# Four of eight x groups split in rows and turned by DMA instead of TensorE, with the key loads and the first value split moved

## The edit

x groups 0 to 3 are split into halves as they lie, 128 rows by 4 x 512, by one ScalarE and one VectorE instruction each, and one DMA transpose per group turns both halves. Groups 4 to 7 are turned by TensorE as before. The keys of each group are loaded later and scanned three groups behind; a second buffer holds one group of scanned values. The first value group is split right behind the first four keys. More banks serve the turning of keys 8 to 11. The first score chunks are evicted later, two of them at once at times, and the first checks of adj move with them.

```diff
-            for k in range(NG):
-                turn_x(k)
-                if k:
-                    query_products(k - 1)
+            for k in range(NG - 1):
+                if k >= 2 and k + 2 < NG:
+                    turn_x(k + 2)
+                query_products(k)
...
+            def turn_rows(k):
+                sp.wait_ge(early_hi, k + 1)
+                sp.wait_ge(early_lo, k + 1)
+                if k == 0:
+                    sp.wait_ge(weight_evacuated, DB + 2)
+                sp.dma_start_transpose(hT_rows[k].rearrange("p h s a n -> p (h s a) n"),
+                                       hhl[k].rearrange("p h s d -> p (h s d)")).then_inc(h_turned[k], 16)
...
+            load_x_group(0)
+            sp.dma_start(wm_s, wm.rearrange("(a p) d -> p a d", p=P)).then_inc(wvm_in, 16)
+            load_x_group(1)
+            sp.dma_start(wv_s, wv.rearrange("(a p) d -> p a d", p=P)).then_inc(wvm_in, 16)
+            sp.dma_start(bm_b, bm.rearrange("(a d) -> a d", a=1).to_broadcast([P, D])).then_inc(wvm_in, 16)
+            load_value_scan(0)
+            turn_rows(0)
+            load_keys(0)
+            load_value_scan(1)
+            load_x_group(2)
+            turn_rows(1)
+            load_value_scan(2)
+            load_x_group(3)
+            load_keys(2)
+            turn_rows(2)
+            sp.wait_ge(value_scanned, 2)
+            load_keys(1)
+            for k in range(NG - 3):
...
+                load_value_scan(k + 3)
+                if k == 0:
+                    turn_rows(3)
+                store_queries(k)
...
+            def upper_rows(k):
+                act.wait_ge(xn_made, GT * k + GT)
+                if k == 3:
+                    act.wait_ge(h_turned[0], 16)
+                act.activation(hhl[k][:, 0], xg[k % 2], ACT.Relu).then_inc(early_hi, 1)
...
+            def lower_rows(k):
+                dve.wait_ge(early_hi, k + 1)
+                dve.scalar_tensor_tensor(hhl[k][:, 1], xg[k % 2], 0.0, hhl[k][:, 0], ALU.max, ALU.subtract).then_inc(early_lo, 1)
...
             layernorm((0, 0))
             norm_scales((0, 0))
-            scans(0)
+            layernorm((0, 1))
+            norm_scales((0, 1))
+            lower_rows(0)
...
             act.wait_ge(scales_made, 2)
             act.wait_ge(q_product, DB * (NG - 1))
             upper_keys(range(GT))
+            split_upper(0)
             for o in range(DB):
                 query(NG - 1, o)
             upper_keys(range(GT, 2 * GT))
-            split_upper(0)
...
+        EVICT_IN = {3: (0, 1), 4: (2, 3), 5: (4,), 6: (5, 6), 7: (7,)}
```

More of the change, by code:

```diff
@@ L44 @@
 EARLY = 14
+DMA_TURNED = 4
 KB = 1024
@@ L132, in program @@
         xg = [rows32(R, 8 * n) for n in range(2)]
-        hT = [view(r, kb, 8, F16).rearrange("p (h a n) -> p h a n", h=2, a=DB) for r, kb in ((KR, 0), (R, 16))]
+        hhl = [rows16(VR, kb) for kb in (24, 32, 40, 24)]
+        hT_rows = [turned16(r, kb) for r, kb in ((KR, 0), (R, 16), (VR, 56), (VR, 48))]
+        hT = [view(r, kb, 8, F16).rearrange("p (h a n) -> p h a n", h=2, a=DB) for r, kb in ((R, 16), (KR, 0), (KR, 8), (R, 16))]
         mhl = view(R, 24, 8, F16).rearrange("p (a h d) -> p a h d", a=DB, h=2)
@@ L145, in program @@
         value_split = [rows16(r, kb) for r, kb in
-                       ((R, 16), (R, 32), (R, 32), (R, 32), (R, 32), (VR, 40), (R, 32), (R, 32))]
-        value_T = [turned16(R, kb) for kb in (40, 16, 48)]
+                       ((R, 0), (R, 16), (R, 32), (R, 32), (R, 32), (VR, 40), (R, 32), (R, 32))]
+        value_T = [turned16(R, kb) for kb in (40, 48)]
         tt = [view(R, 16 * n, 16, F32) for n in range(2)]
         phl = view(R, 32, 8, F16).rearrange("p (b h m) -> p b h m", b=2, h=2)
-        pT = [view(R, kb, 4, F16).rearrange("p (k n) -> p k n", n=P) for kb in (40, 44, 48, 52)]
+        pT = [view(R, kb, 4, F16).rearrange("p (k n) -> p k n", n=P) for kb in (48, 52, 40, 44)]
         b1_b = view(R, 56, 2, F32)
@@ L233, in program @@
         x_loaded = [sem(f"x_loaded{b}") for b in range(2)]
-        key_loaded = [sem(f"key_loaded{b}") for b in range(2)]
-        vscan_in, key_scanned, value_scanned, value_bounded = [sem(n) for n in (
-            "vscan_in", "key_scanned", "value_scanned", "value_bounded")]
+        key_loaded = [sem(f"key_loaded{g}") for g in range(NG)]
+        vscan_in = [sem(f"vscan_in{b}") for b in range(2)]
+        key_scanned, value_scanned, value_bounded = [sem(n) for n in ("key_scanned", "value_scanned", "value_bounded")]
+        early_hi, early_lo = sem("early_hi"), sem("early_lo")
+        h_turned = [sem(f"h_turned{g}") for g in range(DMA_TURNED)]
         var_made, std_made, xn_made, h_hi, h_lo, r_made = [sem(n) for n in (
@@ L244, in program @@
         value_loaded = [sem(f"value_loaded{b}") for b in range(4)]
-        value_turned = [sem(f"value_turned{b}") for b in range(3)]
+        value_turned = [sem(f"value_turned{b}") for b in range(2)]
         split_hi, split_lo, value_product, value_hi, value_lo = [sem(n) for n in (
@@ L292, in key_bank, with key_bank_user @@
         def key_bank(t):
-            return bank(t if t < 2 * GT else GT + t % 2)
+            return bank(t if t < 2 * GT else GT + t % (GT if t < 3 * GT else 2))
+        def key_bank_user(t):
+            return t - GT if t < 3 * GT + 2 else t - 2
         def value_bank(v):
@@ L318, in wait_split_free @@
             if g == 0:
+                eng.wait_ge(hT_made, GT * (NG - 1 - DMA_TURNED))
+            elif g == 1:
                 eng.wait_ge(q_product, DB * NG)
-            elif g == 1:
+            elif g == 2:
                 eng.wait_ge(q_stored[1], 16 * NG // 2)
@@ L324, in wait_split_free @@
             else:
-                before = 4 if g == 6 else g - 1
-                eng.wait_ge(value_turned[TURNED_TO[before]], value_turnings(before))
+                former = 4 if g == 6 else g - 1
+                eng.wait_ge(value_turned[TURNED_TO[former]], value_turnings(former))
         def turned_count(t, m):
@@ L363, in _, with load_x_group, load_keys, load_value_scan @@
                     sp.dma_start(bcol[:, n, :], v.rearrange("(a p) -> p a", p=P)).then_inc(bias_in, 16)
[L364 to L373, removed]
-                if k:
[L375 to L380, removed]
+            def load_x_group(k):
+                if 2 <= k < DMA_TURNED + 2:
+                    sp.wait_ge(early_lo, k - 1)
+                elif k >= 2:
+                    sp.wait_ge(hT_made, GT * (k - 1 - DMA_TURNED))
+                wait_from(sp, r_made, k - 1)
+                sp.dma_start(xg[k % 2], group_rows(x, k)).then_inc(x_loaded[k % 2], 16)
+            def load_keys(k):
+                sp.dma_start(key32[:, k * GT:(k + 1) * GT, :], group_rows(key, k)).then_inc(key_loaded[k], 16)
+            def load_value_scan(k):
+                wait_from(sp, value_scanned, k if k != 2 else 1) if k != 1 else None
+                sp.dma_start(value_scan[k == 1], group_rows(value, k)).then_inc(vscan_in[k == 1], 16)
+            def turn_rows(k):
[5 more added lines that the diff above has]
+                                       hhl[k].rearrange("p h s d -> p (h s d)")).then_inc(h_turned[k], 16)
             def store_queries(k):
@@ L386, in store_queries @@
                              qst[k % 2].rearrange("p s h a n -> p s (h a n)")).then_inc(q_stored[k % 2], 16)
-            for k in range(NG):
-                group_loads(k)
-                if k >= 3:
-                    store_queries(k - 3)
+            load_x_group(0)
[16 more added lines that the diff above has]
+            for k in range(NG - 3):
+                if k + 4 < NG:
+                    load_x_group(k + 4)
+                if k == 1:
+                    sp.wait_ge(h_turned[3], 16)
+                    load_keys(3)
+                if k == 2:
+                    load_keys(4)
+                if k == 3:
+                    load_keys(5)
+                    sp.wait_ge(q_product, 3 * DB)
+                    load_keys(7)
+                if k == 4:
+                    sp.wait_ge(q_product, 4 * DB)
+                    load_keys(6)
+                load_value_scan(k + 3)
+                if k == 0:
+                    turn_rows(3)
+                store_queries(k)
             def load_values(g):
@@ L426, in _ @@
             store_queries(NG - 1)
-            turn_values(0)
+            sp.wait_ge(r_made, NG)
+            sp.wait_ge(hT_made, (NG - DMA_TURNED) * GT)
+            sp.wait_ge(value_turned[TURNED_TO[0]], 16)
+            sp.dma_start(tt[0], adj[rows(0), :]).then_inc(adj_in[0], 16)
+            turn_values(1)
             load_values(2)
-            turn_values(1)
-            load_values(3)
             keep_adj(0, 0)
@@ L434, in _ @@
             turn_values(2)
+            load_values(3)
+            keep_adj(0, 2)
+            sp.wait_ge(value_product, 2 * GT)
+            turn_values(3)
+            sp.wait_ge(value_turned[TURNED_TO[1]], 16)
```

(130 more changed lines are left out.)

54 lines of the change are left out of this document (23 added, 31 removed).

## The computation

```python
h = relu(layernorm(x))                       # x: 4096 x 512, float32
q = h @ Wq.T + bq;  k = key @ Wk.T + bk;  v = value @ Wv.T + bv
scores = (q @ k.T) / 64 * adj                # adj: 4096 x 4096, zeros and ones
scores = where(abs(scores) < 1e-5, -1e9, scores)
x = x + (softmax(scores) @ v) @ Wm.T + bm
h = relu(layernorm(x))
x = x + adj @ (h @ weight) + bias
```

## Where the time went without the edit

| | before |
|---|---|
| median of 3 runs | 2093.1 us (2092.26 to 2095.46) |
| the profiled execution, its time | 2091.03 us |
| the profiled execution, its span | 2089.2 us |
| TensorE (PE) busy | 2053.7 us, 98% |
| VectorE (DVE) busy | 1454.2 us, 70% |
| ScalarE (ACT) busy | 863.4 us, 41% |
| GpSimd (POOL) busy | 143.0 us, 7% |
| DMA, share of 16 engines | 57.1% |

### Profiler output for the unedited kernel

One profiled execution on the slowest core, in us unless ns is written; L12 is line 12 of the kernel. 1 busy time (PEld: TensorE's weight loads), 2 busy tenths in 40 slices (PEclk: granted clock), 3 DMA queues, 4 the chain that ended last, 5 costly groups with the idle time before them and its releaser, 6 DMA issues.

```text
span 2089.2 us, 29340 instructions
## 1 busy us (share of the span) xinstructions
PE 2053.7 (98%) x11281; PEld 1121.2 (54%) x11281; DVE 1454.2 (70%) x2137; ACT 863.4 (41%) x1082; POOL 143.0 (7%) x104
## 2 busy tenths in 40 slices
PE   8898999999999999999999999999999999999999
PEld 4444444444444444444444444444444478888888
DVE  4885567877787778777877887778785764444443
ACT  3795445455445545544554455445543420000000
POOL 0241000000000000000000000000000101111110
PEclk9899999999999999999999999999999999999999
DMA  6766746656645664566456546654666445455541
GB/s 206 266 231 181 204 97 165 183 134 170 191 133 141 169 187 133 148 170 177 136 153 169 170 136 162 174 156 136 166 167 179 133 92 131 121 134 132 135 120 40
DMA packets 545330, 325.25 MB, mean 156 GB/s; under 512 B 472832, under 2 KB 472832, under 8 KB 541184
## 3 DMA queue, kind: packets, MB, share of 16 engines
q1 hardware_dynamic: 545280, 324.59, 57.1%
HBM read 139.99 MB, written 67.11 MB: 99 GB/s over the span
## 4 chain that ended last, share of the span: by engine, by line
PE 92%; DVE 3%; ACT 3%; DMA 1%; issue 1%; SPq 0%; ACTq 0%
PE ps L808 32%; PE ps L819 31%; PE ps L895 19%; PE ps L872 4%; PE ps L799 3%; PE ps L738 1%; PE ps L669 1%; ACT work_region L956 1%; DVE work_region L1243 1%; DMA work_region<-work_region 1%; PE ps L765 0%; DVE stats L1220 0%; DMA work_region<-in_L_gnn_value_dram 0%; ACT work_region L1034 0%; ACT work_region L995 0%
## 5 line engine op out<-in xcount | busy, mean ns | idle before, releaser
L819 PE MATMUL ps<-key_region,work_region 128*128 128x512 f16 x3072 | 671.5, 379 | 0.0
L808 PE MATMUL ps<-value_region,work_region 128*128 128x512 f16 x3072 | 668.1, 379 | 2.7 <-DMA work_region<-work_region 2.7
L808 PEld LDWEIGHTS ps<-value_region,work_region 128*128 128x128 f16 x3072 | 300.6, 98 | 365.3 <-issue 3.2
L819 PEld LDWEIGHTS ps<-key_region,work_region 128*128 128x128 f16 x3072 | 300.8, 98 | 363.0 <-issue 1.4
L1427 DVE SCALAR_TENSOR_TENSOR work_region<-ps,r_s,work_region 128x512 f32<-128x512 f32 x256 | 190.5, 749 | 159.3 <-PE ps L819 145.8
L1062 ACT ACTIVATE work_region<-work_region 128x1024 f32<-128x1024 f32 x128 | 134.8, 1053 | 351.6 <-DVE work_region L1394 351.6
L1598 DVE SCALAR_TENSOR_TENSOR work_region<-ps,sc,work_region 128x256 f32<-128x256 f32 (+3 forms) x112 | 84.1, 751 | 225.5 <-PE ps L895 225.4
L1400 DVE TENSOR_TENSOR work_region<-work_region 128x1024 f16<-128x1024 f32 x128 | 156.2, 1222 | 75.9 <-ACT work_region L1080 75.9
L895 PE MATMUL ps<-key_region,work_region 128*128 128x256 f16 x1792 | 198.2, 273 | 0.0
L895 PEld LDWEIGHTS ps<-key_region,work_region 128*128 128x128 bf16 x1792 | 175.4, 98 | 20.3
L1068 ACT ACTIVATE work_region<-work_region,nbias,sc 128x1024 f32<-128x1024 f32 x128 | 158.4, 1238 | 51.0 <-DVE nbias L1420 51.0
(11 more groups left out here) (153 smaller groups left out, 1466.3 us busy)
## 6 DMA issues: line engine op xcount, KB each, us to landing
work_region<-in_adj_dram SPq DMA_DIRECT2D x32, 2048.0 KB, 8.4
adj_scr<-work_region SPq DMA_DIRECT2D x128, 256.0 KB, 2.6
work_region<-in_L_gnn_value_dram SPq DMA_DIRECT2D x12, 1024.0 KB, 7.9
work_region<-in_x_dram SPq DMA_DIRECT2D x8, 1024.0 KB, 7.3
value_region<-in_L_gnn_key_dram SPq DMA_DIRECT2D x8, 1024.0 KB, 9.2
q_scr<-work_region SPq DMA_DIRECT2D x8, 1024.0 KB, 5.2
work_region<-q_scr SPq DMA_DIRECT2D x32, 256.0 KB, 7.9
work_region<-in_x_dram SPq DMA_DIRECT2D x32, 256.0 KB, 3.9
```

What stands on the lines that cost most here:

```text
L808: last = pe.matmul(bank(6 + b), pT[m][:, lh * (SC // P) + k, :], VV[:, (SC // P) * m + k, rh, :], start=(m == 0 and k == 0 and i == 0), st ...
L819: last = pe.matmul(bank(n % 4), qT[s[1]][:, lh, a, :], KT[:, rh, a, n * D:(n + 1) * D], start=(i == 0), stop=(i == 3 * DB - 1))
```

## Timing with the edit

About level: a run takes 0.21% less time than it did.

The changed kernel takes 2088.9 us (median of 14 runs, 2085.1 to 2093.7) against 2093.0 us (14 runs) before: a ratio of 0.9979, with a 95% interval of 0.9971 to 0.9986. It is 4.1 us faster, where 13 us were forecast. The profiled execution took 2089.28 us (span 2087.5), 1.7 us less than that of before, so the two traces show less than half of the median's gain.

The account below looks back on a forecast made before the run. The prediction took TensorE as nearly gapless after about 170 us, so only a shorter preparation could help, with VectorE and ScalarE nearly full from 60 us. Sum: 2093 - 15 + 2, about 2080 us, range 2069 to 2091 us.

Parts of the forecast that it names:

- The first products start 9 to 10 us sooner: Preparation: without their turns on TensorE, x group 0's query products start at about 52 us instead of 61.48 us.
- Two more turns of about 3 us go between later products: Preparation: last products 16 us or more earlier if TensorE alone sets the pace; 9 to 16 us expected.
- The sum takes 15 us off: Whole kernel: net gain taken off 2093 us, before 2 us are added back for small gaps in the later part.
- the free stretch: 20 to 40 us, VectorE 12.5 us free: layernorm, row terms and two splits, some 9 to 12 us, move in.
- Four DMA transposes cost about 3 us by crowding the queues: Preparation: four 1 MB transposes add 27 us to busy DMA queues, delaying x, key and value groups; about 3 us lost.
- The rival of the forecast, DMA as the pace with 2099 us: Single in-order issuing queue holds loads back; half the transposes exposed, half the gain lost: about 2099 us; slower overall 0.08.
- 2 us from the handover, 2 us lost in the later part: Handover to keys and values gains perhaps 2 us; later, moved evictions and adjacency checks open gaps costing 2 us.
- TensorE runs almost without a gap from 170 us on: After preparation, up to about 170 us, TensorE is nearly gapless; only an earlier start of that part shortens the whole.

## Review

### Why the forecast of 2080 us was wrong

The main cause of the small gain: the change relieved TensorE where it then had to wait for a serial chain of ScalarE and VectorE, so of 9.0 us won at the first query products only 3.1 us were left two groups later. Two experiments show it. In a kernel with smaller value loads (a quarter of value groups 2 to 4), taking VectorE work off that chain (the row sums of two x groups cut to an eighth, and a maximum moved into idle time) brought the median from 2090.6 to 2086.6 us. Putting 32 transposes back on TensorE, half of the 64 that the change took off, cost 1.4 us and moved the turn of x group 4 by only 0.2 us. Behind it a second, independent loss of 12 us cancelled a gain of 10.5 us in the handover to keys and values; moving one value split by one score chunk brought the median from 2088.9 to 2085.2 us.

Step by step:

- The first products start 9 to 10 us sooner, at about 52 us: right. They began at 52.50 us instead of 61.48 us.
- Two more turns of about 3 us go between later products, so the last products come 16 us sooner if TensorE sets the pace, and 9 to 16 us in the end: wrong, and this is the step that failed. The last group's products came 2.6 us sooner. The forecast judged ScalarE and VectorE by their busy time, and read it from 120 to 140 us; between 60 and 100 us in the kernel before it was 16 to 17 of 20 us for VectorE and 14 to 16 us for ScalarE. From 52 to 90 us of the changed kernel ScalarE was busy 29.78 and VectorE 24.76 of 38 us, not full, and yet the limit, since one waited for the other. For each group one chain runs: normalise 2.9 us, high half 1.9 us, low half 2.3 us, row terms 2.4 us, layernorm sums 2.4 us, and small steps back to the next normalise; ahead of group 4 a bias add and a maximum, 3.9 us, stand in it too. In the trace group 3's normalising began 14.1 us behind group 2's and group 4's 17.9 us behind group 3's, together 32.0 us; before it was 31.8 us. Products of a group take TensorE 10.5 us. So the change didn't make the chain faster, it only began it sooner.
- The sum takes 15 us off, and that is the upper end of its own range (16 and 2, less 3). With the lower end of 9 us it would have given 2087 us. That choice is a part of the miss, beside the chain.
- About 10 us of VectorE and ScalarE work moves into the free stretch: right, 5.5 us of VectorE and 4.5 us of ScalarE between 20 and 40 us. Group 4 was normalised at 84.32 us instead of 103.96 us. But little came of it, since ScalarE's order now puts that normalising ahead of the last two evictions of group 1's products, for which group 2's products wait, where group 3's normalising (87.25 us) stood before. No run moved these evictions ahead of it, so how much of the loss the order could give back is open. After that the lead shrank once more, from 3.1 to 2.6 us, although a turn less was left to do: the normalising of group 7 alone held TensorE for 3.19 us.
- Four DMA transposes cost about 3 us by crowding the queues: the transposes took 7.0 to 7.7 us each, near the 6.8 us assumed, and DMA's share was about 1 from 40 to 100 us, but no wait of TensorE in the preparation ended on a transpose. With 2.25 MB of loads taken off there the time was 2090.6 us, no lower than the 2088.9 us of the changed kernel. The rival of the forecast, DMA as the pace with 2099 us, fell too. No run took the transposes themselves out.
- 2 us from the handover, 2 us lost in the later part: the sum of zero came out near (the lead went from 2.6 us at the first score chunk to 1.75 us at the first context product), but by luck, out of two large terms that the forecast didn't have. The forecast took it that TensorE runs almost without a gap from 170 us on, but the kernel before had a wait of 7.37 us there, up to 184.20 us. With the early key and value work in a better place the lead grew to 13.1 us at the fourth chunk; then TensorE stood for 9.13 and 2.16 us and ran 2.2 us slower by the clock, and the lead was 1.1 us. The value group that had its load queued behind the one before, because both now use one buffer, sat ahead of the adj check and of the keys.

Still open: why the runs of one kernel spread over as much as 8.6 us in the changed kernel and 3.3 to 8.7 us in the edited ones (before: 2090.7 to 2096.4 us). In the traces the clock granted from 20 to 40 us was 0.74 to 0.91 in kernels that don't differ up to there, and the first query products began between 50.08 and 53.90 us, which is part of it.

### What to carry to other kernels

Before taking work off the busiest engine, follow for two or three groups what it will wait for next: a chain that hands one group back and forth between two engines sets a pace that neither engine's busy share shows. When an order is shifted, look which group it now asks for first: work that is done far sooner gives little if it is also needed sooner. Work that leaves such a chain, or moves into a wait within it, was worth more here than relief beside it. When a wait ends on in-order queues, look for what stands ahead of the awaited work; a reordering that doesn't take the late item from in front only moves the wait.

### What the hardware showed that was not expected

In these traces a DMA transpose of 1 MB held the issuing queue of SyncE for about 5 us (4.8 to 5.8), while a plain load of 1 MB behind it held it for about 0.6 us. The timeline of SyncE in the changed kernel:

```profile
189.24 4.82 SPq L451 DMA_TRANSPOSE work_region<-work_region  x1
194.12 0.57 SPq L443 DMA_DIRECT2D work_region<-in_L_gnn_value_dram  x1
```

So a load that is issued behind a transpose starts about 5 us late. Here that stood in the chain before the wait of 9.13 us. DMA's share was 0.80 in these 5 us, so whether the load would have landed 5 us sooner in the other order isn't shown; the two weren't swapped in any run.

The same 16 transposes of 128x128 took TensorE 3.68 us behind idle time in the kernel before and 1.97 us in the run that put them back behind steady work. The granted clock was 0.50 in the first case, the lower of its two levels (1.2 and 2.4 GHz), and 1.00 in the second. So nearly half of the relief that they seemed to offer was the slow clock behind idle time.
